# fc2 by Strassen's scheme as well, with W1 in slices that are reloaded in each group

### What does this kernel compute?

```python
def reference(...):                      # x: (4, 2048, 512) float32
    x = x + 0.5 * ffn(layernorm(x))      # a circulant 512x512 map by FFT, plus a bias
    x = x + attn(layernorm(x))
    x = x + 0.5 * ffn(layernorm(x))
    return x

def attn(x):
    h = layernorm(x, norm1_w, norm1_b)
    x = x + s4d(h)                       # a long convolution over time, by channel
    g = layernorm(x, norm2_w, norm2_b)
    g = gelu(g @ fc1_w.T + fc1_b)        # 512 -> 2048
    g = g @ fc2_w.T + fc2_b              # 2048 -> 512
    return x + g
```

### Which lines change?

fc2 goes by the same seven products. Its seven operands from h are three of its four blocks and four sums of the blocks; those from W2 likewise, made once during the convolution. Of the four sums of h two are made on GpSimd (`h_s3`, and `a21 + a22`), two on VectorE (`hid_sums`). High parts of h move from GpSimd to ScalarE (`hid_high`, `sum_high`), low parts stay on VectorE (`hid_low`, `sum_low`). The products go to two alternating PSUM banks, two tiles of 256 columns in each, and VectorE adds each of the seven to the residual (`x2`). The seven high and low operands of h and W2 need more SBUF, so W1 is kept in eight slices, h is written over seven of them, and each group loads them again from DRAM (`reload_w1`), block by block as fc2's products finish.

The core of the diff (the re-laid buffers, the W2 sums made during the convolution and the loads there are left out):

```diff
+        POS = {A11: 0, N2: 1, S1: 2, S4: 3, S3: 4, A12: 5, A22: 6}
+        X11, X2S, X1S, X4S, X3S, X12, X22 = range(PROD)
+        B11, B21, B22, T1, T2, T3, T4 = range(PROD)
+        FC2 = ((X11, B11), (X12, B21), (X2S, T2), (X1S, T1), (X3S, T3), (X4S, B22), (X22, T4))
+        RELOADS = (A11, A12, N2, S1, S3, S4, A22)
...
+        def w1_sb(i, p):
+            return slices(p, 1)[:, 0, POS[i], :].rearrange("p (s k c) -> p s k c", s=2, k=2)
+        def hid(p):
+            return slices(p - 1 if p else HP, 1)[:, 0, :, :].rearrange("p i (s t) -> p i s t", s=2)
...
+            def reload_w1(g, n):
+                i = RELOADS[n]
+                sp.wait_ge(fc2_psum, PROD * g + n + 1)
+                sp.dma_start(slices(0, HP - 1)[:, :, POS[i], :], w1_slices[:, POS[i], 0:HP - 1, :])\
+                  .then_inc(w2_raw[i], 16)
...
-                    for half in range(2):
-                        turn_z2(g + 1, half)
+                    reload_w1(g, 0)
+                    reload_w1(g, 1)
+                    turn_z2(g + 1, 0)
+                    reload_w1(g, 2)
+                    reload_w1(g, 3)
+                    turn_z2(g + 1, 1)
+                    reload_w1(g, 4)
+                    reload_w1(g, 5)
+                    reload_w1(g, 6)
...
-            def hid_high(g, p, lower):
-                ready = (h22_ready, h1_ready)[lower]
-                pool.wait_ge(ready, HP * g + p + 1)
-                if not lower:
-                    pool.wait_ge(h21_ready, HP * g + p + 1)
-                if p == 0 and not lower and not is_first(g):
-                    pool.wait_ge(fc2_psum, 4 * g)
-                pool.sem_inc(gate, 1)
-                pool.tensor_scalar(hid[:, 0, p if lower else HP + p, :], h32[p % 3][:, 0 if lower else 1, :],
-                                   scale(S_H), None, ALU.mult).then_inc(h_high, 1)
+            def hid_sums(g, p):
+                n = HP * g + p
+                for ready in (h1_ready, h21_ready, h22_ready):
+                    pool.wait_ge(ready, n + 1)
+                if not (is_first(g) and p < 2):
+                    pool.wait_ge(sums_low, 2 * (n - 1))
+                a11, a21, a12, a22 = [h32(p, i) for i in range(4)]
+                pool.tensor_tensor(h_s3(p), a11, a21, ALU.subtract).then_inc(sums_done, 1)
+                pool.wait_ge(sums_done, 4 * HP + 2 * n + 1)
+                pool.tensor_tensor(a21, a21, a22, ALU.add).then_inc(sums_done, 1)
...
-                    hid_high(g, p, False)
-                    hid_high(g, p, True)
+                    hid_sums(g, p)
...
+            def hid_high(g, p):
+                if is_first(g) and p == 0:
+                    act.wait_ge(y_stored[7], 64)
+                act.wait_ge(h1_ready, HP * g + p + 1)
+                act.activation(hid(p)[:, X11, 0, :], h32(p, H_A11), ACT.Copy, scale=scale(S_H)).then_inc(h_high, 1)
+                if p % 4 == 3:
+                    act.activation(hid(p)[:, X12, 0, :], h32(p, H_A12), ACT.Copy, scale=scale(S_H))
+                    act.activation(hid(p)[:, X22, 0, :], h32(p, H_A22), ACT.Copy, scale=scale(S_H)).then_inc(h_high, 1)
+                else:
+                    act.activation(hid(p)[:, X12:X22 + 1, 0, :], h32(p, H_A12, 2).rearrange("p (n c) -> p n c", n=2),
+                                   ACT.Copy, scale=scale(S_H)).then_inc(h_high, 1)
+            def sum_high(g, p):
+                n = HP * g + p
+                act.wait_ge(sums_written, KC + 2 * n + 2)
+                act.activation(hid(p)[:, X2S:X4S + 1, 0, :], h32(p, H_A11, 3).rearrange("p (n c) -> p n c", n=3),
+                               ACT.Copy, scale=scale(S_H)).then_inc(sums_high, 1)
+                act.activation(hid(p)[:, X3S, 0, :], h_s3(p), ACT.Copy, scale=scale(S_H)).then_inc(sums_high, 1)
             def step(g, pair, par):
                 for s in range(HP + 1):
                     p, n = s, HP * g + s + 1
                     if s < HP:
                         act.wait_ge(product[A11], n)
-                        if p >= 3:
-                            act.wait_ge(h_low, HC * g + 2 * p - 4)
-                        elif not is_first(g):
-                            act.wait_ge(h_low, HC * g)
-                        act.activation(h32[p % 3][:, 0, low], chain_a(p), ACT.Copy)\
-                           .then_inc(h_first, 1)
+                        if not (is_first(g) and p < 4):
+                            act.wait_ge(sums_low, 2 * (HP * g + p - 3))
+                        act.activation(h32(p, H_A11), chain_a(p), ACT.Copy).then_inc(h_first, 1)
                     if s > 0:
                         q = s - 1
                         act.wait_ge(product[S3], n - 1)
-                        act.activation(h32[q % 3][:, 1, high], chain_a(q), ACT.Copy)\
-                           .then_inc(h_third, 1)
+                        act.activation(h32(q, H_A22), chain_a(q), ACT.Copy).then_inc(h_third, 1)
                         if not is_first(g) and s <= 4:
                             z3_norm(g - 1, 1 - par, s - 1)
                     if s < HP:
                         act.wait_ge(product[N2], n)
-                        act.activation(h32[p % 3][:, 0, high], chain_a(p), ACT.Copy)\
-                           .then_inc(h_second, 1)
+                        act.activation(h32(p, H_A21), chain_a(p), ACT.Copy).then_inc(h_second, 1)
                     if s > 0:
                         act.wait_ge(c22_sum, n - 1)
-                        gelu(g, q, False, high, h32[q % 3][:, 1, high], h22_ready)
+                        gelu(q, h32(q, H_A22), h32(q, H_A22), False, h22_ready)
                         act.wait_ge(product[A22], n - 1)
-                        gelu(g, q, False, low, chain_a(q), h21_ready)
+                        gelu(q, h32(q, H_A12), chain_a(q), False, h21_ready)
                         act.wait_ge(c12_sum, n - 1)
-                        gelu(g, q, True, whole, h32[q % 3][:, 0, whole], h1_ready)
+                        gelu(q, h32(q, H_A11, 2), h32(q, H_A11, 2), True, h1_ready)
+                        hid_high(g, q)
+                    if s > 1:
+                        sum_high(g, s - 2)
+                sum_high(g, HP - 1)
...
+            X2_PARTS = ((0, 0), (0, 0), (0, 1), (1, 1), (1, 1), (0, 1), (1, 0))
+            def x2(g, n, par):
+                tokens, cols = X2_PARTS[n]
+                dve.wait_ge(fc2_psum, PROD * g + n + 1)
+                if n == 0:
+                    dve.wait_ge(r_ready, 4 * g + 4)
+                else:
+                    dve.wait_ge(x2_ready, PROD * g + n)
+                at = rbuf[par][:, tokens, :, cols * CB:(cols + 1) * CB]
+                dve.scalar_tensor_tensor(out=at, in0=fc2_bank(n).rearrange("p (j c) -> p j c", j=2), scalar=scale(C_2),
+                                         in1=at, op0=ALU.mult, op1=ALU.add).then_inc(x2_ready, 1)
...
-            def hid_low(g, p, lower):
-                hc = p if lower else HP + p
-                dve.wait_ge(h_high, HC * g + 2 * p + 1 + lower)
-                dve.scalar_tensor_tensor(out=hid[:, 1, hc, :], in0=h32[p % 3][:, 0 if lower else 1, :],
-                                         scalar=scale(S_H), in1=hid[:, 0, hc, :], op0=ALU.mult,
-                                         op1=ALU.subtract).then_inc(h_low, 1)
+            def low_of(p, a, b, src):
+                return dve.scalar_tensor_tensor(out=hid(p)[:, a:b, 1, :], in0=src.rearrange("p (n c) -> p n c", c=CB),
+                                                scalar=scale(S_H), in1=hid(p)[:, a:b, 0, :], op0=ALU.mult,
+                                                op1=ALU.subtract)
+            def hid_sums(g, p):
+                n = HP * g + p
+                a11, a21, a12, _ = [h32(p, i) for i in range(4)]
+                dve.wait_ge(sums_done, 4 * HP + 2 * n + 2)
+                dve.wait_ge(h_low, 2 * n + 2)
+                dve.tensor_tensor(a11, a21, a11, ALU.subtract).then_inc(sums_written, 1)
+                dve.wait_ge(sums_written, KC + 2 * n + 1)
+                dve.tensor_tensor(a12, a12, a11, ALU.subtract).then_inc(sums_written, 1)
+            def hid_low(g, p):
+                n = HP * g + p
+                dve.wait_ge(h_high, 2 * n + 1)
+                low_of(p, X11, X11 + 1, h32(p, H_A11)).then_inc(h_low, 1)
+                dve.wait_ge(h_high, 2 * n + 2)
+                if p % 4 == 3:
+                    low_of(p, X12, X12 + 1, h32(p, H_A12))
+                    low_of(p, X22, X22 + 1, h32(p, H_A22)).then_inc(h_low, 1)
+                else:
+                    low_of(p, X12, X22 + 1, h32(p, H_A12, 2)).then_inc(h_low, 1)
+            def sum_low(g, p):
+                n = HP * g + p
+                dve.wait_ge(sums_high, 2 * n + 1)
+                low_of(p, X2S, X4S + 1, h32(p, H_A11, 3)).then_inc(sums_low, 1)
+                dve.wait_ge(sums_high, 2 * n + 2)
+                low_of(p, X3S, X3S + 1, h_s3(p)).then_inc(sums_low, 1)
...
                         c22(g, s - 1)
```

(151 more changed lines are left out.)

334 lines of the change are left out of this document (201 added, 133 removed).

### What does the profiler show before the change?

The page is one execution under the profiler, slowest core; times in us unless marked ns, Lnnn a source line. Parts: engine busy times, 40 slices in busy tenths (PEclk is TensorE's granted clock), DMA queues, the critical chain, the costliest instruction groups (busy, mean ns, idle before and its releaser), DMA issues.

```text
span 2025.0 us, 34587 instructions
## 1 busy us (share of the span) xinstructions
PE 1889.9 (93%) x12395; PEld 1188.5 (59%) x12416; DVE 1378.3 (68%) x2394; ACT 917.4 (45%) x1523; POOL 971.3 (48%) x678
## 2 busy tenths in 40 slices
PE   7887888599849999999999999999999999999999
PEld 6443344376636657575665757566575756657574
DVE  3789999778967565666666566666656666665663
ACT  3577778665644434243343424334342533424250
POOL 0687778555336435253543425354343635434361
PEclk9999999799979999999999999999999999999999
DMA  7153337379991432323142232314233232323221
GB/s 260 63 188 125 125 109 261 100 213 288 282 284 42 79 80 75 66 64 70 53 79 74 70 78 63 70 53 79 67 75 80 63 64 58 79 61 75 65 43 42
DMA packets 283004, 210.63 MB, mean 104 GB/s; under 512 B 193106, under 2 KB 227538, under 8 KB 281043
## 3 DMA queue, kind: packets, MB, share of 16 engines
q1 hardware_dynamic: 282836, 208.35, 38.0%
HBM read 103.97 MB, written 66.56 MB: 84 GB/s over the span
## 4 chain that ended last, share of the span: by engine, by line
PE 77%; DVE 10%; issue 4%; ACT 3%; DMA 2%; POOL 2%; SPq 1%; DVEq 0%; ACTq 0%; POOLq 0%
PE psum L1974 33%; PE psum L1930 29%; PE psum L1837 9%; PE psum L1888 2%; DVE bn L1248 2%; PE psum L1800 1%; PE psum L1879 1%; DVE arena L1405 1%; DVE ring L1455 1%; PE psum L1897 1%; DVE va L1241 1%; POOL arena L693 1%; DMA taps<-taps_copies 1%; DVE bn L1413 1%; ACT ring L967 1%
## 5 line engine op out<-in xcount | busy, mean ns | idle before, releaser
L1974 PE MATMUL psum<-arena 128*128 128x512 f16 x3072 | 668.3, 379 | 0.0
L1930 PE MATMUL psum<-arena 128*128 128x256 f16 x5376 | 598.1, 273 | 29.1 <-DMA arena<-taps 23.4
L1930 PEld LDWEIGHTS psum<-arena 128*128 128x128 f16 x5376 | 524.9, 98 | 105.6 <-issue 31.2
L1974 PEld LDWEIGHTS psum<-arena 128*128 128x128 f16 x3072 | 300.6, 98 | 355.6
L1837 PE MATMUL psum<-m_parts,taps 128*128 128x512 f16 x1536 | 359.0, 390 | 47.2 <-DVE taps L1377 44.2
L826 POOL TENSOR_SCALAR arena<-ring,sc 128x512 f16<-128x512 f32 x192 | 298.4, 1566 | 136.2 <-ACT ring L1091 131.1
L1837 PEld LDWEIGHTS psum<-m_parts,taps 128*128 128x128 f16 x1536 | 151.2, 100 | 228.0 <-issue 68.1
L673 POOL TENSOR_TENSOR va<-va,mhalf 128x4 f32<-128x4 f32 x47 | 48.2, 1026 | 468.7 <-DVE va L1241 468.3
L1105 ACT ACTIVATE ring<-psum 128x256 f32<-128x256 f32 x96 | 36.9, 384 | 358.3 <-PE psum L1930 347.7
L826 POOL TENSOR_SCALAR arena<-spare,sc 128x512 f16<-128x512 f32 x64 | 99.4, 1565 | 182.3 <-ACT spare L1091 180.4
L1675 DVE SCALAR_TENSOR_TENSOR arena<-ring,sc,arena 128x512 f16<-128x512 f32 x192 | 178.5, 930 | 11.8 <-POOL arena L826 11.8
(11 more groups left out here) (202 smaller groups left out, 2440.1 us busy)
## 6 DMA issues: line engine op xcount, KB each, us to landing
arena<-in_x SPq DMA_DIRECT2D x16, 1024.0 KB, 7.5
x_scratch<-arena SPq DMA_DIRECT2D x16, 1024.0 KB, 5.3
taps<-taps_copies SPq DMA_DIRECT2D x64, 256.0 KB, 4.2
y_scratch<-arena SPq DMA_DIRECT2D x32, 512.0 KB, 6.1
arena<-y_scratch SPq DMA_DIRECT2D x15, 1024.0 KB, 6.1
arena<-x_scratch SPq DMA_DIRECT2D x15, 1024.0 KB, 5.5
out<-arena SPq DMA_DIRECT2D x15, 1024.0 KB, 4.3
taps<-taps_copies SPq DMA_DIRECT2D x64, 128.0 KB, 4.5
```

The source lines that it names most:

```text
L1930: last = pe.matmul(chain(p), w1_sb[i][:, a, k, p * P:(p + 1) * P], gt[:, 4 * i + 2 * b + k, :], start=start and n == 0, stop=stop and n == ...
L1974: last = pe.matmul(bank(4 + j % 2), hid[:, a, hc, j * P:(j + 1) * P], w2_sb[:, b, hc, :], start=(p == 0 and not lower and n == 0), stop=(p ...
```

### How long did it take before?

| | before |
|---|---|
| time, median of 3 | 2026.84 us |
| profiled execution: time / span | 2026.81 us / 2025.0 us |
| TensorE matmul busy | 1889.9 us, 93% |
| VectorE busy | 1378.3 us, 68% |
| ScalarE busy | 917.4 us, 45% |
| GpSimd busy | 971.3 us, 48% |
| mean granted TensorE clock | 0.976 |
| DMA moved | 210.63 MB |

### What was expected?

TensorE was taken to bound the second half's sixteen groups. Per group, +20 us of fc1 steps and 2 of delayed sums, net of 4.4 gained in fc2, gave 17.6 x 16 = 282 us: 2309 us in all, range 2170 to 2410.

### Did it help?

New time over old: 1.2185, so slower.

The change made the kernel slower: 2473.55 us median (2458.5 to 2477.44, 4 runs) beside 2026.92 us, a ratio of 1.2185 with a 95% interval of 1.2132 to 1.2239. The profiled execution took 2476.08 us, its span is 2473.6 us, 448.6 us more than before.

What follows compares the result with a forecast made beforehand.

Steps and rivals of the forecast that it cites:

- a gain of 70 us in fc2: fc2 on TensorE: 5376 matmuls of 256 columns replace 3072 of 512, 598.1 us for 668.3, a gain of 4.4 per group.
- a price of 352 us in longer steps: fc1's steps lengthened by added ScalarE and VectorE work: 20 us per group, plus 2 for delayed fc2 product sums.
- The 2 us per group counted for VectorE's late additions: At fc2's start: VectorE's backlog delays the first product sums, 2 us more per group.
- The loop in fc1's step: Eviction, VectorE's sums to c12, last gelu, next eviction: 4.6 us, about TensorE's step, so work added inside lengthens it.
- The size of one step, 8.6 us: One fc1 step: low parts +2.3 and high parts 2.2, together +4.5, some 0.5 in slack: about 8.6 us.
- The low parts: VectorE ahead of c12: seven 256-wide blocks, about 3.3 us instead of 0.9, at 0.93 for 512 wide.
- five full steps of +4.0: Of eight fc1 steps per group, five lengthen fully, +20 us per group; a group's first steps lag little.
- the second feed-forward as a cover: Inside fc1's steps: the second feed-forward covers part of two more steps, so these were not counted as full.
- The strongest way to the other side: Low parts much shorter without GpSimd writing high parts beside them, loop within TensorE's step: 1957 us; faster had chance 0.10.

### Why was the prediction right in direction and too small?

**What was forecast.** 2309 us, that is 282 us slower, from a gain of 70 us in fc2 and a price of 352 us in longer steps; 2473.55 us were measured, outside the range of 2170 to 2410.

**The main cause.** TensorE, which had set the pace alone, now waits: 359 us from the first group on, where it had waited 6. The largest part comes from making high and low parts of seven operands, three blocks of h and four sums, inside fc1's steps. This work on ScalarE and VectorE lies between one eviction of an fc1 product and the next, so that a step of 4.6 to 4.8 us became one of 7.3 to 8.1. With those parts made for 32 of 256 columns only, and all else as it was, the kernel took 2234.0 us in one run, 240 of the 447 us less, and the step from the fourth eviction to the fifth 5.70 us for 8.05. The second cause is W1, loaded again in each group: without the loads the kernel took 2381.5 us, 92 less. With both away it took 2125.1 us in one run, so that 98 us over the kernel before are neither. As fc2's matmuls were then 76 us below what they had been, some 170 us go with the order, the sums and the number of instructions of the scheme.

**The gain in fc2.** It was taken as 70.2 us, the price of the same matmul shape in fc1. fc2's matmuls fell from 668.3 to 620.6 us, 48 us. The shape is right: with the splitting narrowed they took 592.1 us. The rest are matmuls at a lowered clock: in one group the first 4.7 us of fc2 had a mean granted clock of 0.70, the 28 us behind them 1.00. The 2 us per group counted for VectorE's late additions of fc2's products were right too (28 us of waits in 16 groups).

**The loop in fc1's step.** That it was already as long as TensorE's step, and that added work would lengthen it, was right; an engine that the page shows at 65% (VectorE) or 49% (ScalarE) sets the pace here by its place in a chain. The size of one step, 8.6 us, was a little high. The low parts took 2.7 us where 3.3 were counted: VectorE's split of 512 columns takes 746 ns without GpSimd's work beside it, not 930.

**The sum of the waits.** 352 us forecast and 353 us of added waits measured agree by chance. The forecast was of longer steps, and the waits are of other parts: 185 us in fc1's steps (11.6 per group, where 20 were counted), 74 us for transfers at the head of a group, 66 us of the second feed-forward for VectorE, 28 us in fc2.

**The step that failed.** It is the count of what grows: five full steps of +4.0, 20 us per group, with the reload of W1 at nothing, the second feed-forward as a cover that costs nothing, and every matmul at its old price. A group became 27.7 us longer by the mean, and the forecast was 17.6. Where the time went, from one eviction of fc1's first product to the next and then through fc2, in us, mean of groups 2 to 16:

| stretch | before | after | W1 not loaded again | matmuls added |
|---|---|---|---|---|
| 1st to 2nd eviction | 2.6 | 3.2 | 2.8 | 2.8 |
| 2nd to 3rd, W1 arrives | 4.6 | 10.4 | 6.4 | 7.9 |
| 3rd to 4th | 4.8 | 7.3 | 7.3 | 7.3 |
| 4th to 5th | 4.6 | 8.1 | 8.1 | 8.1 |
| 5th to 7th, with the second feed-forward | 19.4 | 26.5 | 26.5 | 24.3 |
| 7th to 8th | 4.7 | 7.7 | 7.8 | 7.8 |
| 8th to fc2's first matmul | 4.2 | 9.8 | 9.8 | 9.1 |
| fc2 | 42.9 | 40.4 | 40.5 | 42.1 |
| fc2's last matmul to the next 1st eviction | 1.2 | 3.2 | 1.5 | 4.5 |
| whole group | 88.95 | 116.63 | 110.49 | 113.66 |

The full steps cost less than 4.0 each, +2.5 to +3.5, but almost no stretch was spared: the one where W1 arrives grew by 5.8, the two with the second feed-forward by 7.1 together, the last by 5.6. Two of the terms that stood at nothing were measured by taking them away: without the loads the kernel took 92 us less, and with the second feed-forward in one piece again, instead of two halves that wait for VectorE, it took 2413.0 us, 61 less.

The third is the clock. The waits in the groups are short, at most 4.5 us, and many, and behind them the granted clock falls. fc1's own matmuls, which the change does not touch, went from 598.1 to 686.6 us busy, the second feed-forward's from 168.5 to 207.9, and fc2's stayed 22 above their shape: 150 us in all. That closes TensorE's account (353 - 70 + 150 = 433 of the 447 us, 9 more are the groups' later start), but it is not what the clock costs in time. Adding 122 matmuls with unused results per group ahead of the longest waits raised the mean granted clock from 0.915 to 0.962 and brought 102 us of matmul time back, and the kernel got faster by 46 us (2427.8). In a step whose length the other engines set, 8.1 us from the 4th eviction to the 5th, full speed gained nothing; it gained time where TensorE itself is on the chain, as in the second feed-forward. How much of the 447 us the clock costs by itself stays open; the added matmuls cost time too, fc2's stretch going from 40.4 to 42.1 us.

The Trainium skill (TensorE: Matmul & The Clock Gate, section "HAM oscillation — how this bites in real kernels") describes the same thing in a kernel that waits for transfers between its matmul groups: each group then begins at half the clock. This trace agrees, 24 matmuls in 5.35 us after a short wait and in 7.04 us after one of 2.36 us; only here most of the waits are for other engines, and this one was shorter than the ones described there.

**The strongest way to the other side** was that the low parts get much shorter without GpSimd beside them and the loop stays inside TensorE's step. They did get shorter, by a fifth. Even with high and low parts cut to 32 columns, and with no loads, the step was 5.70 us for TensorE's 4.6, so a faster VectorE alone would not have brought the 70 us. A kernel that leaves the high parts on GpSimd was not tried.

### What carries over to other kernels?

When one engine is busy without a gap, saving work on it pays only as far as the loops through the other engines are shorter than its step; read that from the timeline, how closely each engine follows the one before, and not from their shares. Work added to a full in-order engine has no free place: moved away from one chain it stands in another, as when VectorE's sum ahead of its splits shortened one step from 8.05 to 7.12 us by the mean and the kernel took 60 us more. Behind a wait of TensorE look also at what its next matmuls lose in clock, and whether it stands on the chain there: of 150 us of slower matmuls here, 102 came back when most of the clock did, and 46 us of time.

### What did the runs show of the hardware that had not been expected?

With waits of at most 4.5 us each in the groups, and TensorE busy in 80% of the span, the mean granted clock was 0.915, for 0.976 before, and the loss shows as busy time and not as idle time. Matmuls whose results nobody reads bring most of it back: 102 us of matmul time for 232 us of added ones, put mostly into time that had been idle (the waits fell by 158 us).

VectorE's split of 128 x 512 to float16 took 930 ns by the mean of one row in the kernel before, where GpSimd makes the high parts, and 746 ns with that work on ScalarE instead. The trace of the kernel before shows more. Of its 256 splits the 31 with no GpSimd high part beside them took 0.74 to 0.75 us; the 145 that began within 0.4 us of the start of such a part (1.57 us long) took 0.84 to 1.19 us; the 80 that began 0.7 us or more behind its start took 0.74 us again. So the longer time goes with GpSimd's work beside the split, and with its first part alone.

Transfers delay each other within a group: with seven loads of 896 KB in each group the read of 1024 KB of y took 12.1 us to land by the median, without them 5.6, and 6.1 in the kernel before.
